# Transposed adjacency from a block-ordered load and VectorE's 32x32 transpose in a hypergraph and attention kernel

**Profile.** One profiled execution on the slowest core, in us unless ns is written; L12 is line 12 of the kernel. 1 busy time (PEld: TensorE's weight loads), 2 busy tenths in 40 slices (PEclk: granted clock), 3 DMA queues, 4 the chain that ended last, 5 costly groups with the idle time before them and its releaser, 6 DMA issues.

```text
span 880.7 us, 16205 instructions
## 1 busy us (share of the span) xinstructions
PE 844.6 (96%) x6240; PEld 798.7 (91%) x6240; DVE 670.1 (76%) x1656; ACT 491.5 (56%) x1048; POOL 223.1 (25%) x203
## 2 busy tenths in 40 slices
PE   5879999999999999999999999999999999999985
PEld 5768999989999899999989999998999999899974
DVE  5875877878788786877878687787868778787774
ACT  3527537393673838467283745728375472936542
POOL 2412233321223332122332113233221323212201
PEclk9999999999999999999999999999999999999998
DMA  8011011103011110301111030111202011010001
GB/s 277 5 48 25 12 38 49 50 1 96 1 49 49 48 49 1 96 2 49 48 49 49 1 97 1 49 49 31 67 1 90 8 49 49 14 35 1 25 1 48
DMA packets 29869, 37.61 MB, mean 43 GB/s; under 512 B 2656, under 2 KB 21216, under 8 KB 29792
## 3 DMA queue, kind: packets, MB, share of 16 engines
q1 hardware_dynamic: 27936, 34.48, 12.7%
q10 hardware_dynamic: 1856, 2.10, 0.7%
HBM read 28.19 MB, written 8.39 MB: 42 GB/s over the span
## 4 chain that ended last, share of the span: by engine, by line
PE 83%; DVE 5%; ACT 5%; issue 3%; POOL 2%; DMA 1%; ACTq 0%; SPq 0%; POOLq 0%; DVEq 0%
PE ps L1063 75%; PE ps L1076 3%; PE ps L1135 2%; PE ps L1106 1%; POOL square_sum L423 1%; PE ps L1160 1%; DMA x_sb<-in_x_dram 1%; ACT square L579 1%; ACT expo L534 1%; PE ps L1181 1%; ACT att_hi L545 1%; ACT expo L539 1%; ACT hid_hi L566 0%; ACT hid L568 0%; POOL rstd L432 0%
## 5 line engine op out<-in xcount | busy, mean ns | idle before, releaser
L495 ACT ACTIVATE edge_hi<-ps,Be 128x256 fp32r<-128x256 f32 x128 | 51.7, 471 | 159.8 <-DVE Be L765 147.2
L432 POOL TENSOR_TENSOR rstd<-var_eps,minus_half 128x4 f32<-128x4 f32 x16 | 30.4, 1902 | 254.4 <-DVE var_eps L840 254.4
L667 DVE TENSOR_TENSOR att_lo<-expo,att_hi 128x512 fp32r<-128x512 f32 x64 | 73.6, 1189 | 21.6 <-ACT att_hi L545 21.6
L1063 PE MATMUL ps<-edge_hi,incT 128*128 128x256 f32 (+1 forms) x512 | 86.0, 290 | 3.2 <-DVE edge_lo L768 2.4
L1063 PE MATMUL ps<-node_hi,inc 128*128 128x256 f32 (+1 forms) x512 | 83.7, 285 | 1.7 <-ACT node_hi L584 1.7
L1063 PE MATMUL ps<-node_lo,inc 128*128 128x256 f32 x512 | 82.4, 283 | 0.0
L1063 PE MATMUL ps<-edge_lo,incT 128*128 128x256 f32 x512 | 82.2, 282 | 0.0
L1063 PEld LDWEIGHTS ps<-edge_hi,incT 128*128 128x128 f32 x512 | 70.6, 191 | 4.4 <-issue 2.8
L1063 PEld LDWEIGHTS ps<-node_hi,inc 128*128 128x128 f32 x512 | 70.7, 191 | 2.5 <-ACT node_hi L584 2.5
L1063 PEld LDWEIGHTS ps<-node_lo,inc 128*128 128x128 f32 x512 | 70.7, 191 | 0.4
L1063 PEld LDWEIGHTS ps<-edge_lo,incT 128*128 128x128 f32 x512 | 70.4, 190 | 0.7 <-DVE edge_lo L776 0.4
(11 more groups left out here) (144 smaller groups left out, 2222.2 us busy)
## 6 DMA issues: line engine op xcount, KB each, us to landing
adj_sb<-in_adj_dram SPq DMA_DIRECT2D x16, 1024.0 KB, 5.2
x_sb<-in_x_dram SPq DMA_DIRECT2D x16, 512.0 KB, 5.0
out_dram<-out_sb SPq DMA_DIRECT2D x16, 512.0 KB, 3.2
adjT<-in_L_gnn_W_dram ACTq DMA_DIRECT2D x2, 512.0 KB, 8.4
X_pair<-in_L_gnn_Wk_dram ACTq DMA_DIRECT2D x1, 768.0 KB, 11.2
z<-in_L_gnn_Wv_dram ACTq DMA_DIRECT2D x1, 256.0 KB, 11.8
z<-in_L_gnn_aw_dram SPq DMA_DIRECT2D x1, 256.0 KB, 6.3
z<-in_L_gnn_bk_dram SPq DMA_DIRECT2D x2, 128.0 KB, 6.1
```

The lines of the kernel that those rows point to most:

```text
L432: eng.tensor_tensor(rstd0[:, :], var_eps0[:, :], minus_half[:, :], ALU.pow).then_inc(rstd0_ready, 1)
L495: eng.activation(edge_hi[:, t, 0:D], src, ACT.Copy, scale=Be[:, t:t + 1]).then_inc(edge_hi_ready, 1)
L667: eng.tensor_tensor(dst, src, high.bitcast(f32), ALU.subtract).then_inc(done, 1)
L1063: last = eng.matmul(dst[:, 0:width], stationary, moving, start=(n == 0), stop=(n == len(terms) - 1))
```

**Old kernel.**

- median of 3 runs: 880.23 us (879.8 to 884.06)
- the profiled execution's own time: 882.47 us
- its span: 880.7 us
- TensorE matmul busy: 844.6 us (96%)
- TensorE weight load busy: 798.7 us (91%)
- VectorE busy: 670.1 us (76%)
- ScalarE busy: 491.5 us (56%)
- GpSimd busy: 223.1 us (25%)
- TensorE's share of the chain that ended last: 83%
- granted TensorE clock: 0.991

**Task.**

```python
def hypergraph_conv(x, adj, W, b):
    H = (adj != 0).astype(x.dtype)
    w = adj.reshape(N, -1)[:, :C]          # first row of adj
    xw = einsum('ncd,hd->nch', x, W)
    Dn = 1 / einsum('nce,ne->nc', H, w)    # 0 where the sum is 0
    Be = 1 / H.sum(axis=1)                 # 0 where the sum is 0
    m = Be[:, :, None] * einsum('nce,nch->neh', H, xw)       # gather
    return Dn[:, :, None] * einsum('nce,neh->nch', H, m) + b # scatter

# layer 0
h = layer_norm(relu(hypergraph_conv(x, adj, W1, b1)), gamma, beta)
x = _layernorm(x + (hypergraph_conv(h, adj, W2, b2) + x))
# layer 1, with X = x
e = leaky_relu(sj[:, None, :] + si[:, :, None] + ab[0], 0.2)
alpha = A * exp(e)
transition = alpha / (sum(alpha, -1) + 1e-12)
for k in range(3):
    H = H + Xk @ Wk[k] + bk[k]
    Xk = einsum('bij,bjd->bid', transition, Xk)
x = _layernorm(x + relu(H))
```

**Patch.** From the third sample on, `adjT` no longer comes from TensorE. The adjacency is loaded a second time, by four DMAs of a sample, into `adj_blocks`, in pieces of 32 elements (128 B), so that 32x32 blocks lie where their transposes belong; VectorE's 32x32 transpose turns each block, in four instructions of 128x512. The last hop of sample r is cut in two halves: the first runs between the second gather and the second scatter of body r, the second where the whole was. The normalisation of X and the rounding of x into `node_hi` move from VectorE to ScalarE, with a shift computed on GpSimd. GpSimd's five operations for the residual become one, with a halved scale `Dn_half` and a quarter of the epsilon. The sums and statistics of the residual are taken in pairs of tiles.

```diff
+            def load_blocks(s):
+                eng.wait_ge(adjT_ready, 4 * s)
+                for b in range(NB):
+                    src = adj[s].rearrange("(f j) (t b i) -> b j t f i", j=Q, b=NB, i=Q)[b]
+                    dst = adj_blocks[b * Q:(b + 1) * Q, :, :].rearrange("j t (f i) -> j t f i", i=Q)
+                    eng.dma_start(dst, src).then_inc(blocks_loaded, 16)
...
# sync, body
                 if prepare:
                     load_adj(r + 2)
+                    load_blocks(r + 2)
                 if last_hop:
                     store_out(r - 1)
...
# gpsimd
-            def double_x(s):
+            def prepare_resid(s):
...
-                eng.tensor_tensor(resid[:, :, :], x_sb[:, :, :], x_sb[:, :, :], ALU.add).then_inc(twice_x, 1)
-                eng.wait_ge(twice_x, s + 1)
-                for t in range(NT):
-                    eng.tensor_tensor(resid[:, t, :], resid[:, t, :], b2_row[:, :], ALU.add).then_inc(resid_ready, 1)
+                eng.tensor_tensor(resid[:, :, :], x_sb[:, :, :], b2_row[:, :].unsqueeze(1).to_broadcast([P, NT, D]),
+                                  ALU.add).then_inc(resid_ready, 1)
...
             def power_sum(s):
                 eng.wait_ge(sum_moments, 6 * (s + 1))
                 eng.tensor_tensor(rstd0[:, :], var_eps0[:, :], minus_half[:, :], ALU.pow).then_inc(rstd0_ready, 1)
+                eng.wait_ge(rstd0_ready, s + 1)
+                eng.tensor_tensor(shift0[:, :], neg_mean0[:, :], rstd0[:, :], ALU.mult).then_inc(shift0_ready, 1)
...
# scalar
+            def split_x(s):
+                eng.wait_ge(x_loaded, 16 * (s + 1))
+                wait(eng, gather2_psum, 2 * s)
+                eng.activation(node_hi[:, :, 0:D], x_sb[:, :, :], ACT.Copy).then_inc(x_hi_ready, 1)
+
+            def normalise_X(r):
+                eng.wait_ge(shift0_ready, r + 1)
+                for t in range(NT):
+                    eng.activation(X[:, t, :], resid[:, t, :], ACT.Identity, bias=shift0[:, t:t + 1],
+                                   scale=rstd0[:, t:t + 1]).then_inc(X_ready, 1)
...
             def body(r, last_hop, first_layer, prepare):
                 s = r + 1
+                normalise_X(r)
                 if first_layer:
                     split_edges(s, 0)
                 split_XT(r)
...
                 if prepare:
-                    copy_adjT(s + 1)
+                    split_x(s + 1)
...
# vector
+            def turn_blocks(s, t):
+                eng.wait_ge(blocks_loaded, 16 * NB * (s - PE_TRANSPOSED + 1))
+                eng.wait_ge(att_ready, 4 * (s - 2) + t + 1)
+                eng.transpose(adjT[:, s % 2, t, :], adj_blocks[:, t, :]).then_inc(adjT_ready, 1)
...
             def residual_sum(s):
...
+                for pair in ((0, 1), (2, 3)):
+                    eng.wait_ge(scatter2_psum, 2 * s + pair[0] // 2 + 1)
+                    for t in pair:
+                        eng.scalar_tensor_tensor(resid[:, t, :], half(4, t), Dn_half[:, t:t + 1], resid[:, t, :],
+                                                 ALU.mult, ALU.add).then_inc(sum_ready, 1)
+                    for t in pair:
+                        eng.wait_ge(sum_ready, 4 * s + t + 1)
+                        eng.bn_stats(stats0[:, t, :], resid[:, t, :]).then_inc(sum_stats, 1)
...
             def body(r, last_hop, first_layer, prepare):
                 s = r + 1
-                normalise(r)
                 if first_layer:
                     edges(s)
...
                 weigh_attention(r, 2)
                 weigh_attention(r, 3)
+                if prepare:
+                    turn_blocks(s + 1, 0)
                 attention_low(r, 0)
                 attention_low(r, 1)
+                if prepare:
+                    turn_blocks(s + 1, 1)
...
                 if first_layer:
                     hidden_norm(s)
+                if prepare:
+                    turn_blocks(s + 1, 2)
+                    turn_blocks(s + 1, 3)
+                if first_layer:
                     hidden_out(s)
...
# tensor
-            def last_hop_product(r):
-
-                eng.wait_ge(adjT_ready, min(4 * (r + 3), 4 * B) if isinstance(r, int) else 4 * (r + 3))
+            def last_hop_product(r, h):
+
...
-                for t in range(NT):
+                for t in (2 * h, 2 * h + 1):
...
                 if last_hop:
-                    last_hop_product(r - 1)
+                    last_hop_product(r - 1, 1)
                 transpose_X(r)
...
                 first_hop(r)
                 if first_layer:
                     gather2(s)
-                if prepare:
-                    transpose_adj(s + 1)
-                if first_layer:
+                    last_hop_product(r, 0)
                     scatter2(s)
```

More of the change, by code:

```diff
@@ L55, in resnorm_hypergraph_attention_kernel @@
     SLOPE = 0.2
+    Q = 32
+    NB = P // Q
+    PE_TRANSPOSED = 2
     SMALLEST = float(np.finfo(np.float32).tiny)
@@ L92, in resnorm_hypergraph_attention_kernel @@
         adjT = sb("adjT", [P, 2, NT, C])
+        adj_blocks = sb("adj_blocks", [P, NT, C])
         x_sb = sb("x_sb", [P, NT, D])
@@ L114, in resnorm_hypergraph_attention_kernel @@
         expo = sb("expo", [P, NT, C])
-        w2_plain_sb = sb("w2_plain_sb", [P, 2, C])
         att_hi = sb("att_hi", [P, NT, C], f32r)
@@ L130, in resnorm_hypergraph_attention_kernel @@
         Dn = sb("Dn", [P, NT])
+        Dn_half = sb("Dn_half", [P, NT])
         hid_mean = sb("hid_mean", [P, NT])
@@ L140, in resnorm_hypergraph_attention_kernel @@
         gap_square0 = sb("gap_square0", [P, NT])
-        mean0 = sb("mean0", [P, NT])
+        neg_mean0 = sb("neg_mean0", [P, NT])
+        shift0 = sb("shift0", [P, NT])
         var_eps0 = sb("var_eps0", [P, NT])
@@ L163, in resnorm_hypergraph_attention_kernel @@
         w2_gamma = out_sb[:, :, :]
-        w2_plain = w2_plain_sb[:, :, :].rearrange("p a n -> p (a n)").rearrange("p (t d) -> p t d", d=D)
+        w2_plain = hid[:, 0:2, :].rearrange("p a n -> p (a n)").rearrange("p (t d) -> p t d", d=D)
         wv_raw = z1[:, 0:DT, :]
@@ L201, in resnorm_hypergraph_attention_kernel @@
         adj_loaded = sem("adj_loaded")
+        blocks_loaded = sem("blocks_loaded")
         x_loaded = sem("x_loaded")
@@ L251, in resnorm_hypergraph_attention_kernel @@
         x_lo_ready = sem("x_lo_ready")
-        twice_x = sem("twice_x")
+        b2_halved = sem("b2_halved")
+        Dn_halved = sem("Dn_halved")
+        shift0_ready = sem("shift0_ready")
         resid_ready = sem("resid_ready")
@@ L339, in load_adj @@
                 wait(eng, inc_ready, s)
-                wait(eng, adjT_psum, 4 * s)
+                wait(eng, adjT_psum, 4 * min(s, PE_TRANSPOSED))
                 eng.dma_start(adj_sb[:, :, :], adj[s].rearrange("(t p) e -> p t e", p=P)).then_inc(adj_loaded, 16)
+            def load_blocks(s):
[4 more added lines that the diff above has]
+                    eng.dma_start(dst, src).then_inc(blocks_loaded, 16)
             def load_x(s):
                 wait(eng, x_lo_ready, s)
-                wait(eng, twice_x, s)
+                wait(eng, resid_ready, s)
                 eng.dma_start(x_sb[:, :, :], x[s].rearrange("(t p) d -> p t d", p=P)).then_inc(x_loaded, 16)
@@ L366, in layer0 @@
                 load_adj(1)
[L368 to L374, removed]
             def body(r, last_hop, first_layer, prepare):
-                addresses(r)
                 if first_layer:
@@ L436, in layer0 @@
                 eng.wait_ge(b2_loaded, 16)
-                double_x(0)
+                eng.tensor_scalar(b2_row[:, :], b2_row[:, :], 0.5, None, ALU.mult).then_inc(b2_halved, 1)
+                eng.wait_ge(b2_halved, 1)
+                prepare_resid(0)
                 for n, (k, hi, lo, c0) in enumerate(hops):
@@ L448, in body @@
                 if first_layer:
-                    double_x(s)
+                    prepare_resid(s)
                 if last_hop:
@@ L610, in layer0 @@
                 split_edges(0, 1)
+                split_x(1)
+                eng.wait_ge(wk_lo_ready, K)
             def body(r, last_hop, first_layer, prepare):
                 s = r + 1
+                normalise_X(r)
                 if first_layer:
@@ L743, in split_input @@
                 eng.tensor_scalar(inc[:, :, :], adj_sb[:, :, :], 0.0, None, ALU.not_equal).then_inc(inc_ready, 1)
-                eng.wait_ge(x_loaded, 16 * (s + 1))
-                eng.tensor_copy(node_hi[:, :, 0:D], x_sb[:, :, :]).then_inc(x_hi_ready, 1)
+                if s == 0:
+                    eng.wait_ge(x_loaded, 16)
+                    eng.tensor_copy(node_hi[:, :, 0:D], x_sb[:, :, :]).then_inc(x_hi_ready, 1)
                 eng.wait_ge(x_hi_ready, s + 1)
                 low(node_lo[:, :, :], x_sb[:, :, :], node_hi[:, :, 0:D], x_lo_ready)
+            def turn_blocks(s, t):
+                eng.wait_ge(blocks_loaded, 16 * NB * (s - PE_TRANSPOSED + 1))
+                eng.wait_ge(att_ready, 4 * (s - 2) + t + 1)
```

(33 more changed lines are left out.)

**Forecast.** The prediction took TensorE as the bound: 880 us, less 23.4 us of transposes, plus 7 us for the longer chain, gives 864 us. It expected between 855 and 877 us, with chances of 0.82 faster, 0.08 within 0.5%, 0.10 slower.

**After the run.** Run time went down by 1.5%.

The changed kernel takes 868.9 us (median of 4 runs, 868.32 to 870.03) against 882.11 us for the kernel before in the same comparison (4 runs, 879.8 to 884.06): a ratio of 0.9853, 95% interval 0.9836 to 0.9871. The profiled execution has a span of 867.5 us, 13.2 us less than before. It is 1.5% faster, inside the range of the prediction, by somewhat less than the 16 us that was forecast.

The account below looks back on a forecast made before the run.

Parts of the forecast that it names:

- TensorE as the bound: Whole kernel: TensorE is busy for 844.6 us of the 880.7 us span and sets the end.
- the transposes as 23.4 us: Adjacency transposes ahead of the second scatter: 14 of 16 sets go, 1.67 us each, 23.4 us off TensorE.
- half a hop as cover for edge_lo: Between second gather and second scatter: half the last hop, 2.87 us, is longer than the transposes and covers the wait.
- 0.5 us a sample for the longer chain and for edge_hi queued behind it: After the second scatter: chain of 6.7 to 7.0 us against 6.7 us of cover, edge_hi behind normalisation; 7 us in all.
- The sum for the end of the kernel: Last bodies: no separate term; the only charge for the chain was 0.5 us a sample, 7 us in all.
- Block transposes about 0.7 us each and harmless: VectorE: four 128x512 block transposes, about 0.7 us each, a wash against normalisation and cast of x, mostly in idle stretches.
- The small pieces as the danger: Block load: 16 us expected; at twice or three times that, TensorE stalls 2 us or more a sample, about 890 us.

**Why the prediction was right, and which term it lacked.**

**What made the kernel faster.** The 14 sets of adjacency transposes hold TensorE, the engine at 96%, for 1.67 us each, 23.4 us. Alone, their removal is worth little: with the transposes and the copies of their results left out of the kernel before, nothing put in their place and nothing else changed, the kernel took 874.27 us (ratio 0.9901), since each body then waits for edge_lo, the low part of the gathered result, between the second gather and the second scatter and saves only 0.49 us. The main cause of the gain is the pair of steps: the transposes leave TensorE, and half of the last hop, work that had to be done anyway, fills the wait they had stood in. With the hop put back whole and all else as changed, the 14 bodies took 720.85 us instead of 711.05, and the kernel 874.16 us.

**TensorE as the bound, the transposes as 23.4 us, half a hop as cover for edge_lo: right.** The 14 bodies got 17.3 us shorter, which is 23.4 less 6.1 us of new waits, and in the trace the second scatter follows the half hop without a gap.

**0.5 us a sample for the longer chain and for edge_hi queued behind it: right in place and, with some luck, in size.** It was 0.43 us a body: 0.64 us of waits ahead of and in the transposes of X and in the first scatter, less about 0.2 us that came back at places that the forecast did not name. The chain from the end of the second scatter to the transposes of X was 6.84 us (413.38 to 420.22), where 6.7 to 7.0 had been estimated. The cause is ScalarE's normalisation: it is slower (2.08 us against 1.38 on VectorE), stands behind one more step on GpSimd, and has edge_hi queued after it. With the normalisation back on VectorE the kernel took 857.47 us and the 14 bodies 7.3 us less; what each of the three is worth stays open.

**The sum for the end of the kernel: this step failed.** The prediction charged 0.5 us for each of 14 samples, took a gather and half a hop as the cover of the chain everywhere, and put down nothing for the end. In the last full body there is no gather of a next sample, so the last hop is the only cover. In the kernel before it was 5.76 us long, from its first group of matmuls to the transposes of X, and the stretch behind it ran at full pace:

```profile
836.15 0.64 PE L1063 MATMUL ps<-turn_hi,att_hi 128*128 128x256 f32 x4
...
841.91 1.04 PE L1160 MATMUL ps<-ident,X_pair 128*128 128x128 f32 x8
...
844.57 0.40 PE L1063 MATMUL ps<-wk_hi,XT_lo 128*128 128x260 f32 x2
844.81 0.40 PE L1063 MATMUL ps<-wk_hi,XT_hi 128*128 128x260 f32 x2
```

The chain itself takes 5.88 us there in the changed kernel, from the end of the scatter at 819.10 to 824.98. With half of the hop moved ahead, TensorE idled 2.84 us before the last transposes of X:

```profile
819.10 0.65 PE L1099 MATMUL ps<-turn_hi,att_hi 128*128 128x256 f32 x4
...
824.98 1.89 PE L1196 MATMUL ps<-ident,X_pair 128*128 128x128 f32 x8 [2.84 <-ACT X_pair L517]
...
828.52 0.64 PE L1099 MATMUL ps<-wk_hi,XT_lo 128*128 128x260 f32 x2
828.96 0.64 PE L1099 MATMUL ps<-wk_hi,XT_hi 128*128 128x260 f32 x2
```

Behind that gap the granted clock stood at 0.57 of full speed for the next 8 us, a mix of the levels of 1.2 and 2.4 GHz, and groups of two 260-column matmuls took 0.43 to 0.44 us from start to start instead of 0.24. The end got 5.8 us longer in all. With the last hop of that one sample left whole, the clock stayed at 1.00 and the kernel took 863.07 us. The Trainium skill, in "TensorE: Matmul & The Clock Gate", section "Part 1: The HAM clock gate (the "warmup" mystery)", says: "the default state is throttled, and activity releases the throttle". By that rule a gap ahead of a dependent stretch can cost more than itself, and the trace agrees: against the kernel with that hop whole, 1.58 us in the body with the gap and 3.87 us in the one behind it.

**The arithmetic.** The forecast was 880 - 23.4 + 7 = 864 us. In spans, the changes were -23.4, +6.1 in the bodies, +5.8 at the end and -1.7 at the start, -13.2 together against the -16 forecast (-23.4 + 7 is -16.4). The 1.7 us at the start, which is not in the forecast and hardly more than the scatter there (1.1 and 1.5 us between executions with the same start), hid part of the missing term. The rest of the distance to 868.9 us is the base: the kernel before had a median of 882.11 in this comparison, not 880.23.

**Block transposes about 0.7 us each and harmless: right.** All 56 took 669 to 714 ns, and no other engine waited for one. The Trainium skill, in "VectorE: DVE Perf Modes", section "The three transpose paths", says that VectorE turns 32x32 blocks only and calls that useful for some layouts. In this kernel the load lays the blocks where the whole transpose wants them, and each instruction took 0.70 us for 128x512 (median).

**The small pieces as the danger: not so.** The forecast allowed 16 us for the 8,192 pieces of a sample, at 32 ns of a DMA engine for each. From 411 to 419.5 us, 6,008 packets, 5,510 of them of under 512 B, took 101% of the 16 engines' time, which is 23 ns each. In the trace the load is issued from 410.25 on and the DMA engines are busy until about 422, part of it with the 1 MB of `adj_sb`; the first use is at 440.83, and no VectorE instruction waited for the load:

```profile
410.25 8.75 SPq L358 DMA_DIRECT2D adj_blocks<-in_adj_dram  x4
...
440.83 0.71 DVE L779 STREAM_TRANSPOSE adjT<-adj_blocks 128x512 f32<-128x512 f32 x1
```

A kernel with this load, the block transposes and the moved steps, and with the hop whole, was as fast (0.9904) as one with none of these and no transposes on TensorE (0.9901), so together they cost nothing measurable.

**What to carry to other kernels.**

Work taken off the busiest engine is worth what is left after the wait that it stood in; look for the dependence on both sides of it, and have other ready work to put there. When work is moved from one gap to another, check every body of the loop for the cover it leaves, above all the last, where the next iteration's work is missing. A step at the end of a chain that the busiest engine waits for belongs on the engine that does it soonest, even if that engine is the fuller one.

**What the runs showed of the hardware that was not expected.**

- Near the end of the kernel the clock fell behind idle gaps of TensorE of 2.84 us (0.57 over the next 8 us) and of 1.87 us with the normalisation on VectorE (0.79 over the next 8.1 us); with the hop whole and no such gap it was 1.00.
- A gap of this size makes the fall possible and not certain. Near the start TensorE idles 1.65 to 1.67 us ahead of the second gather's first matmuls in all six profiled kernels, with nearly the same work ahead of it. In four of them the clock then fell to 0.50 (in the changed kernel from 48 to 50 us), and in two it stayed at 1.00 up to 60 us. The changed kernel took 1.5 us longer to its first full body than one with the same start and no such fall.
- A load in pieces of 128 B moved about half as many bytes a second as one in rows of 2 KB, and issuing it held SyncE long: 8.75 us for the four issues of one sample. DMA of the changed kernel from 411 to 419.5 us, in 40 slices:

```profile
GB/s 96 0 77 116 241 357 405 395 386 424 424 376 424 414 376 324 218 214 219 210 175 138 201 91 113 164 166 157 152 148 79 12 10 11 13 73 193 142 218 216
```

```profile
L358 SPq DMA_DIRECT2D adj_blocks<-in_adj_dram x56: 593/1852/6424, 55.5 to 720.8; - x56
```

  The slices around 400 GB/s are the 1 MB of `adj_sb`, those near 200 and below the blocks. One issue of 2,048 pieces held the queue's engine for 1852 ns in the median and 6424 at most. It had no other work then.
- VectorE's 128x512 subtraction for att_lo took 1188 ns on average and that for hid_lo 710 ns, in shape alike. Shortest, median and longest of each, in ns:

```profile
L693 DVE TENSOR_TENSOR att_lo<-expo,att_hi x64: 676/1062/1787, 86.8 to 841.8; 128x512 fp32r<-128x512 f32 x64
L693 DVE TENSOR_TENSOR hid_lo<-hid,hid_hi x64: 679/693/1787, 32.5 to 793.0; 128x512 fp32r<-128x512 f32 x64
```

  The difference goes with GpSimd's 128x512 operations on two tiles or one. The 4 of att_lo and the 63 of hid_lo that overlap none of them took 679 to 695 ns. Of the 60 of att_lo that do, 15 meet one only in their last 0.34 us and took 676 to 681 ns, and the other 45 took 1051 to 1787 ns. The one of hid_lo that meets one took 1787 ns. What holds the instruction up, the profile does not show, so the mechanism stays open.
